# A pass over 50,000 nodes: three additions move from GpSimd to VectorE, one scaling from VectorE to ScalarE

## The edit

`dense_a` (x + bias) becomes the first instruction of VectorE's a1, `dense_t` (x1 + beta) becomes two additions in a3, and `dense_u` (+ x2) a second addition in b(2). The scaling of x1 leaves VectorE's a2 for a new part of ScalarE, `dense_x1`, with lag 0 and at the head of ScalarE's list; for it, `root` of the first norm also makes the negated, scaled mean (4 instructions in place of 2). GpSimd's `root` parts move one turn earlier. The buffers of the additions go away, and the waits move with them: in `dense_a4`, the wait for x2's buffer is now on b(2) of VectorE.

```diff
@@ -291,7 +291,7 @@
         st = sb("st", [P, 4, NT, 6])
         mvs = sb("mvs", [P, 4, 2, NT, 2])
         rs = sb("rs", [P, 4, 2, NT])
-        nmr = sb("nmr", [P, 4, NT])
+        nmr = sb("nmr", [P, 6, NT])
         half = sb("half", [P, NT])
 
         Hflat = H[:, :, :].rearrange("p j e -> p (j e)")
@@ -306,8 +306,8 @@
                   for n in range(2))
         at3 = 2 * 4 * NT * D
         same = Hflat[:, at3:at3 + 2 * ET * ET * P].rearrange("p (b n q) -> p b n q", b=2, n=ET * ET)
-        dx, da, dx1, dy, dt_, dx2, dxm, dx3 = (dense_buf(n) for n in (2, 2, 2, 2, 2, 2, 2, 2))
-        dsig, dT, du = dense_buf(3), dense_buf(3), dense_buf(2)
+        dx, da, dx1, dy, dx2, dxm, dx3 = (dense_buf(n) for n in (2, 2, 2, 2, 2, 2, 2))
+        dsig, dT = dense_buf(3), dense_buf(3)
         PS = [ctx.enter_context(nc.psum_tensor(f"ps{i}", [P, 512], fp32)) for i in range(8)]
 
         def bc(ap, n):
@@ -398,8 +398,7 @@
         s_asc = two("s_acc_rows_scattered")
         s_accp = sem("s_acc_padding")
         s_dl = two("s_nodes_loaded")
-        s_da_ = sem("s_dense_a")
-        s_dtt = sem("s_dense_t")
+        s_dX = sem("s_dense_x1")
         s_A = [sem(f"s_dense_A{n}") for n in range(5)]
         s_Bm = [sem(f"s_dense_B{m}") for m in range(3)]
         s_rd = [sem(f"s_dense_rstd{n}") for n in range(4)]
@@ -408,7 +407,6 @@
         s_dM = [sem(f"s_dense_product{m}") for m in range(3)]
         s_dS = [sem(f"s_dense_sigmoid{m}") for m in range(3)]
         s_dR = [sem(f"s_dense_rows_kept{m}") for m in range(3)]
-        s_du = sem("s_dense_x2_added")
         s_dN = sem("s_dense_x3")
         s_dx1 = two("s_x1_stored")
         s_dx3 = two("s_x3_stored")
@@ -431,8 +429,8 @@
         AGG = [4 + 1 + 2 + 2 * ET, ET + 1]
         XO = [ET, 1]
         Z1 = 2 + 2 * ET
-        DA1, DA2, DA3 = 2 * NT, 1 + NT + 2 * NT, NT + 2 + 2 * NT
-        DB = [1, 1, 1 + 2 * NT]
+        DA1, DA2, DA3 = 1 + 2 * NT, 1 + 2 * NT, NT + 3 + 2 * NT
+        DB = [1, 1, 2 + 2 * NT]
         mark = {}
         block = ctx.enter_context(nc.Block())
         N_LOADS = 26
@@ -739,20 +737,17 @@
             def dense_a1(g, b, r, first):
                 c = Chain(dve, s_A[0])
                 c.start(g, DA1)
-                hold(dve, s_da_, g + 1)
+                hold(dve, s_dl[b], r * 16 + 16)
+                if not first:
+                    hold(dve, s_dX, g - 1)
+                c.inc(v.tensor_tensor(da[:, b], dx[:, b], bc(bias_bc[:], NT), ALU.add))
                 stats(c, lambda i: da[:, b, i, :], NT, 0, b)
                 c.finish()
 
             def dense_a2(g, b, r, first):
                 c = Chain(dve, s_A[1])
                 c.start(g, DA2)
-                hold(dve, s_rd[0], g * 2 + 2)
-                hold(dve, s_A[0], g * DA1 + DA1)
-                if not first:
-                    hold(dve, s_dx1[b], r * 16)
-                    hold(dve, s_dtt, g - 1)
-                scale(c, lambda i: da[:, b, i, :], lambda i: dx1[:, b, i, :], NT, 0, b)
-                c.sync()
+                hold(dve, s_dX, g + 1)
                 if not first:
                     hold(dve, s_A[3], g - 1)
                 c.inc(v.tensor_tensor(dy[:, b], dx1[:, b], bc(bo_bc[:], NT), ALU.add))
@@ -767,8 +762,8 @@
                 scale(c, lambda i: dy[:, b, i, :], lambda i: dy[:, b, i, :], NT, 1, b)
                 c.sync()
                 c.link(v.tensor_tensor(dy[:, b], dy[:, b], bc(gam_bc[:], NT), ALU.mult))
-                hold(dve, s_dtt, g + 1)
-                c.inc(v.tensor_tensor(dy[:, b], dy[:, b], dt_[:, b], ALU.add))
+                c.link(v.tensor_tensor(dy[:, b], dy[:, b], dx1[:, b], ALU.add))
+                c.inc(v.tensor_tensor(dy[:, b], dy[:, b], bc(bet_bc[:], NT), ALU.add))
                 stats(c, lambda i: dy[:, b, i, :], NT, 2, b)
                 c.finish()
 
@@ -783,10 +778,10 @@
                             hold(dve, s_dN, g * NT - NT)
                     else:
                         hold(dve, s_Bm[m - 1], g * DB[m - 1] + DB[m - 1])
+                    c.inc(v.tensor_tensor(dxm[:, b], (dx2, dxm, dxm)[m][:, b], dsig[:, m], ALU.add))
                     if m == 2:
-                        hold(dve, s_du, g + 1)
-                    c.inc(v.tensor_tensor(dxm[:, b], (dx2, dxm, du)[m][:, b], dsig[:, m], ALU.add))
-                    if m == 2:
+                        c.sync()
+                        c.inc(v.tensor_tensor(dxm[:, b], dxm[:, b], dx2[:, b], ALU.add))
                         stats(c, lambda i: dxm[:, b, i, :], NT, 3, b)
                     c.finish()
                 return body
@@ -1170,10 +1165,20 @@
                                      ACT.Copy, scale=2.0).then_inc(s_dR[m], 1)
                 return turned, rows_out
 
+            def dense_x1(g, b, r, first):
+                hold(act, s_rd[0], g * 4 + 4)
+                if not first:
+                    hold(act, s_dx1[b], r * 16)
+                    hold(act, s_A[2], g * DA3 - DA3)
+                for i in range(NT):
+                    last = a.activation(dx1[:, b, i, :], da[:, b, i, :], ACT.Identity, scale=rs[:, 0, b, i:i + 1],
+                                        bias=nmr[:, 4 + b, i:i + 1])
+                last.then_inc(s_dX, 1)
+
             def dense_a4(g, b, r, first):
                 hold(act, s_rd[2], g * 4 + 4)
                 if not first:
-                    hold(act, s_du, g - 1)
+                    hold(act, s_Bm[2], g * DB[2] - DB[2])
                     hold(act, s_dT[0], g * 2 - 2)
                 for i in range(NT):
                     last = a.activation(dx2[:, b, i, :], dy[:, b, i, :], ACT.Identity, scale=rs[:, 2, b, i:i + 1],
@@ -1192,7 +1197,7 @@
             exps(0)
             act.wait_ge(s_agg[0], EG * AGG[0])
             (turned0, rows0), (turned1, rows1), (turned2, rows2) = (dense_m(m) for m in range(3))
-            skewed(act, [(turned0, 2), (turned2, 3), (rows0, 2), (rows2, 3), (turned1, 2), (dense_a4, 1), (rows1, 2),
+            skewed(act, [(dense_x1, 0), (turned0, 2), (turned2, 3), (rows0, 2), (rows2, 3), (turned1, 2), (dense_a4, 1), (rows1, 2),
                          (dense_scale, 3)])
             for q in range(2):
                 hold(act, s_cs[0][q], (PAIRS + 1 - q) * 16)
@@ -1699,7 +1704,7 @@
                 c.sync()
                 fetch(slot_of_node[:, :], None, lambda i: cur2[:, b, i:i + 1], cur, b, s_gmap[b])
 
-            def root(ready, count, out_sem, which, n, with_mean=False, nmr_second=False, squeeze=None):
+            def root(ready, count, out_sem, which, n, with_mean=False, nmr_at=0, squeeze=None):
 
                 per = 4 if with_mean else 2
 
@@ -1707,7 +1712,7 @@
                     c = Chain(pool, out_sem)
                     c.start(g, per)
                     w, u = (b, 0) if which is None else (which, b)
-                    at_ = 2 + b if nmr_second else b
+                    at_ = nmr_at + b
                     hold(pool, ready, g * count + count)
                     if squeeze is None:
                         c.link(q.tensor_scalar(rs[:, w, u, 0:n], mvs[:, w, u, 0:n, 1], LN_EPS, None, ALU.add))
@@ -1742,29 +1747,11 @@
             for b in range(2):
                 pool.wait_ge(s_scat[b], (PAIRS + 1 - b) * 64)
 
-            def dense_a(g, b, r, first):
-                hold(pool, s_dl[b], r * 16 + 16)
-                if not first:
-                    hold(pool, s_A[1], g * DA2 - DA2)
-                q.tensor_tensor(da[:, b], dx[:, b], bc(bias_bc[:], NT), ALU.add).then_inc(s_da_, 1)
-
-            def dense_t(g, b, r, first):
-                hold(pool, s_A[1], g * DA2 + DA2)
-                if not first:
-                    hold(pool, s_A[2], g * DA3 - DA3)
-                q.tensor_tensor(dt_[:, b], dx1[:, b], bc(bet_bc[:], NT), ALU.add).then_inc(s_dtt, 1)
-
             pool.wait_ge(s_agg[0], EG * AGG[0])
-            def dense_u(g, b, r, first):
-                hold(pool, s_Bm[1], g + 1)
-                if not first:
-                    hold(pool, s_Bm[2], g * DB[2] - DB[2])
-                q.tensor_tensor(du[:, b], dxm[:, b], dx2[:, b], ALU.add).then_inc(s_du, 1)
-
-            skewed(pool, [(dense_u, 4), (root(s_A[0], DA1, s_rd[0], 0, NT), 1), (look_up, 0),
-                          (root(s_A[2], DA3, s_rd[2], 2, NT, True, True), 2), (dense_a, 0),
-                          (root(s_A[1], DA2, s_rd[1], 1, NT), 1), (dense_t, 1),
-                          (root(s_Bm[2], DB[2], s_rd[3], 3, NT, True), 4)])
+            skewed(pool, [(root(s_A[0], DA1, s_rd[0], 0, NT, True, 4), 0), (look_up, 0),
+                          (root(s_A[2], DA3, s_rd[2], 2, NT, True, 2), 1), 
+                          (root(s_A[1], DA2, s_rd[1], 1, NT), 0), 
+                          (root(s_Bm[2], DB[2], s_rd[3], 3, NT, True), 3)])
             for g in (EG - 2, EG - 1):
                 b = g % 2
                 pool.wait_ge(s_gmap[b], (PAIRS + 1 - b) * 64)
@@ -1809,7 +1796,7 @@
                     hold(pool, s_z, g * Z1 - Z1)
```

(6 more changed lines are left out.)

## The program it belongs to

```python
x = _layernorm(x + _L0_gnn_ref(x, edge_weight, src, dst, ...), axis=-1)
x = _layernorm(x + _L1_gnn_ref(x, edge_index, ..., gamma, beta), axis=-1)
x = _layernorm(x + _L2_gnn_ref(x, edge_index, Ws, att_src, att_dst, bias), axis=-1)
x = _layernorm(x + _L3_gnn_ref(x, edge_index, edge_attr_64, ...), axis=-1)

def _L1_gnn_ref(...):          # its end
    out = out @ W_out + b_out
    out = out + x
    mu = jnp.mean(out, axis=-1, keepdims=True)
    var = jnp.var(out, axis=-1, keepdims=True)
    out = (out - mu) * jax.lax.rsqrt(var + LN_EPS) * gamma + beta

def _L2_gnn_ref(...):          # three rounds
    for m in range(Ws.shape[0]):
        x = x + jax.nn.sigmoid(_gat_conv(x, src, dst, Ws[m], att_src[m], att_dst[m], bias[m], n))
```

## Where the time went without the edit

| | |
|---|---|
| median of 3 runs | 5708.13 us (5690.53 to 5714.08) |
| profiled execution | 5710.08 us, span 5708.3 us |
| VectorE (DVE) busy | 3460.6 us, 61% |
| GpSimd (POOL) busy | 3937.9 us, 69% |
| ScalarE (ACT) busy | 1996.6 us, 35% |
| TensorE (PE) busy | 2459.8 us, 43% |

### Profiler output for the unedited kernel

How to read it: one execution, slowest core, us unless ns; L and a number is a source line. 1 busy time by engine, 2 the same in 40 slices (tenths; PEclk the granted TensorE clock), 3 DMA queues, 4 the chain that set the end, 5 groups by cost and what they waited for, 6 DMA issues and landing times. The chain is left out here.

```text
span 5708.3 us, 72935 instructions
## 1 busy us (share of the span) xinstructions
PE 2459.8 (43%) x13019; PEld 2062.9 (36%) x13019; DVE 3460.6 (61%) x12007; ACT 1996.6 (35%) x4948; POOL 3937.9 (69%) x4160
## 2 busy tenths in 40 slices
PE   4666000044454454446516664544200008888820
PEld 3666000044444444445415554434100005555520
DVE  1000857899889988736687657766544435555544
ACT  1111000056566566623215554434322222222256
POOL 5777775488888888746415557778677775676664
PEclk9999999977667667779856556666555558999965
DMA  2222012233333333322202226745433333333356
GB/s 68 72 72 72 8 46 72 81 120 144 132 138 142 132 141 141 128 77 78 57 13 87 87 92 209 228 154 171 144 111 112 113 94 60 59 60 61 59 154 219
DMA packets 326429, 600.07 MB, mean 105 GB/s; under 512 B 60813, under 2 KB 171830, under 8 KB 326324
## 3 DMA queue, kind: packets, MB, share of 16 engines
q1 hardware_dynamic: 228008, 460.18, 23.3%
q0 software_dynamic: 91296, 113.23, 9.9%
q10 hardware_dynamic: 7020, 25.60, 1.1%
HBM read 266.87 MB, written 335.97 MB: 106 GB/s over the span
## 5 line engine op out<-in xcount | busy, mean ns | idle before, releaser
L1075 ACT ACTIVATE work<-ps 128x512 f32<-128x512 f32 (+2 forms) x919 | 450.2, 531 | 950.4 <-PE ps L1368 264.8
L1819 POOL DMA_INDIRECT work<-t,gsrc x588 | 646.2, 1099 | 181.4 <-issue 169.1
L1470 PE MATMUL ps<-ident,H 128*128 128x128 f32 x1176 | 222.1, 351 | 1057.4 <-ACT H L1179 565.2
L1716 POOL TENSOR_TENSOR rs<-rs,half 128x8 f32<-128x8 f32 (+1 forms) x392 | 576.4, 1470 | 55.3 <-POOL rs L1713 0.2
L1470 PEld LDWEIGHTS ps<-ident,H 128*128 128x128 f32 x1176 | 177.0, 181 | 1089.2 <-issue 1064.4
L565 DVE BATCH_NORM_STATS2 st<-H 128x6 f32<-128x128 f32 x1960 | 402.4, 277 | 137.8 <-DMA H<-acc 111.2
L1713 POOL TENSOR_SCALAR rs<-mvs 128x8 f32<-128x8 f32 (+1 forms) x343 | 190.2, 555 | 418.4 <-DVE mvs L568 410.9
L1650 POOL DMA_INDIRECT work<-in_x,cur x392 | 371.3, 947 | 147.4 <-issue 109.5
L1907 POOL DMA_INDIRECT acc<-work,idx_add x196 | 308.0, 1571 | 187.1 <-issue 160.7
L1075 ACT ACTIVATE H<-ps 128x512 f32<-128x512 f32 (+1 forms) x392 | 224.0, 602 | 548.7 <-PE ps L1343 480.3
L1343 PE MATMUL ps<-wext,H 128*128 128x130 f32 x2352 | 391.5, 310 | 0.0
(11 more groups left out here) (321 smaller groups left out, 8550.2 us busy)
## 6 DMA issues: line engine op xcount, KB each, us to landing
t<-work SPq DMA_DIRECT2D x144, 520.0 KB
t<-H SPq DMA_DIRECT2D x96, 512.0 KB, 2.6
work<-t SPq DMA_DIRECT2D x84, 455.0 KB, 5.2
work<-t SPq DMA_DIRECT2D x147, 256.0 KB
sums_now<-work SPq DMA_DIRECT2D x84, 448.0 KB, 2.5
t<-work SPq DMA_DIRECT2D x56, 455.0 KB, 3.2
H<-in_x SPq DMA_DIRECT2D x48, 512.0 KB
acc<-H SPq DMA_DIRECT2D x48, 512.0 KB, 3.7
```

Source lines behind the costliest of these rows:

```text
L1075: a.activation(to, of, ACT.Copy).then_inc(sem_, 1)
L1470: last = t.transpose(PS[q][:, i * P:(i + 1) * P], xi, ident[:])
L1716: c.inc(q.tensor_tensor(rs[:, w, u, 0:n], rs[:, w, u, 0:n], half[:, 0:n], ALU.pow))
L1819: q.indirect_dma_start(out=got[:, n % 3, i, :], out_offset=None, in_=t2[k - 2][:, :], in_offset=bass.IndirectOffsetOnAxis(ap=gsrc[:, lo + ...
```

## Measured

New time over old: 1.0586, so slower.

The changed kernel takes 6034 us (median of 4, 6026 to 6040) beside 5699 us of the kernel before in the same runs: 1.0586 of its time, 95% interval 1.0552 to 1.0621, which is 335 us more. The profiled execution has a span of 6031.9 us.

A forecast was written before the change was run, and what follows sets the result against it. It took a ring of waits through the engines, not any engine's work, to bound the pass: terms sum to 33.9 us a group, 7.7 more, over 48 periods 370 us, giving 6078 us. Forecast 6070 us, between 5940 and 6135 us.

The forecast's parts named there:

- a ring of waits through the engines: In the pass, two waits of ScalarE for VectorE in the same turn close a longer ring: 33.9 us, 7.7 more a group.
- alone that would save time: 7 us of additions off GpSimd, 2.2 us of scaling off VectorE and fewer holds, against three added additions of 1.23 us.
- its sketch of a faster outcome: Both waits come out hidden and VectorE's own work sets the period: 22.2 us a group, 5516 us; chance of faster 0.06.
- `root` on GpSimd, to the start of x1's scaling: GpSimd's step after a1: 4.0 us, read from 1908.58 to 1914.28 less 1.7 that the wide addition still ran.
- turned tiles to b(0): From the end of x1's scaling to VectorE's b(0): 7.7 us, read from 1917.46 to 1925.12.
- TensorE's product in it may shrink or grow with its clock: TensorE's slow product inside the 7.7 us ahead of b(0) could get shorter or longer; no size given.
- The sum: Ring terms from the end of b(2): 33.9 us, 7.7 more a group; over 48 periods 370 us, giving 6078 us.

## Review

### Why the prediction was right

The prediction said that the pass is held by a ring of waits through the engines, that the change makes this ring longer although it takes work off the two busiest engines, and that a turn goes from 26.2 to 33.9 us: 6070 us in all. Measured were 6034 us, with turns of 26.8 and 34.2 us. The ring was right; two of its terms and the turn that it was compared with were off, and the errors partly cancelled.

**The main cause.** ScalarE takes its parts strictly in order, and the change puts two parts that wait for VectorE in the same turn ahead of work for which VectorE waits: the new scaling of x1 stands at the head of the list, and the scaling of x2, ahead of round 1's sigmoids, now waits for the end of b(2). VectorE's waits for sigmoids went from 1.5 to 11.0 us a turn, while its work fell by 2.2. With the scaling of x1 back on VectorE alone the kernel took 5834 us; with round 1's sigmoids ahead of the scaling of x2 alone, 5834 us; with both, 5712 us, level with the kernel before (1.0005, interval 0.9993 to 1.0018). So the two edits together bring back 322 of the 335 us. The exchange moves no work; putting x1's scaling back takes its 3.2 us of work out of the ring along with its wait, so the 200 us there are not the wait's alone. The `root` parts, which the change moves one turn earlier in GpSimd's list, stayed there in the level kernel too and aren't the cause either. With the order and the work kept and only the wait of the scaling of x2 moved forward, to the last reader of its buffer, the kernel took 1.0387 of before in place of 1.0586, 2.4 us less a turn. Each of the two edits alone takes 200 us away, and the sum of the two is more than both together bring, since at 27.3 us a turn another ring takes over, that of the kernel before: b(2), `root` of the last norm on GpSimd, the scaling of x3, turned tiles, product, sigmoids, b(0), a2, b(2).

**That the additions on VectorE would by themselves save time** was said in the prediction ("alone that would save time"). This missed. With both edits in and all three additions on VectorE nothing was saved against the kernel before. Nor was anything lost, so the additions alone don't explain the loss. VectorE no longer loses time beside GpSimd's wide additions (the wide additions of the sigmoids took 1788 ns in the mean before and 1215 ns after), but the ring of the kernel before holds the turn at 27.3 us, with the second addition of b(2), 1.3 us, now inside it. The prediction had seen that this ring and not VectorE's work set the turn, and yet its sketch of a faster outcome took VectorE's own work, 22.2 us a turn, as the bound; the nearest kernel that was run came to 27.3. In the changed kernel the additions aren't free either: with beta's, which lies beside the ring, left out, the kernel took 6029 us, 5 us less, and the wait behind it grew by the same 1.33 us a turn; but those of a1 and b(2), 1.3 us each, are 2.6 of the 34.1 us below. No run left these out.

**The terms of the ring**, from the end of b(2), in us (of VectorE's parts, a1, a2 and a3 make the sums and statistics of the first three norms, b(0), b(1) and b(2) add the sigmoids of the three rounds):

| step | forecast | after |
|---|---|---|
| scaling of x2, then sigmoids of round 1 | 4.5 | 4.6 |
| b(1) | 1.2 | 1.15 |
| a1, now with its addition | 3.6 | 3.7 |
| `root` on GpSimd, to the start of x1's scaling | 4.0 | 5.1 |
| scaling of x1 | 3.2 | 3.1 |
| turned tiles to b(0) | 7.7 | 6.7 |
| b(0) | 1.2 | 1.1 |
| a2, without its scaling | 3.6 | 3.6 |
| b(2), with its second addition | 4.9 | 5.0 |
| sum | 33.9 | 34.1 |

Two terms missed, by 1.1 and 1.0 us, and it was luck that they cancelled. `root` was taken too short: two of its small instructions on 8 elements a partition took 1.11 and 1.14 us, where the same two of another `root` in that turn took 0.25 and 0.20 us with VectorE idle, because they fall beside wide instructions of a3 on VectorE with two inputs. (Its first instruction went the other way, from 1.21 us in the turn that the forecast was read from to 0.26.) The Trainium skill's "SBUF — State Buffer", sections "Who interferes with whom" and "Summary: rules for kernel authors", says that an instruction of VectorE with two inputs in SBUF contends with one of GpSimd that reads SBUF, and that the later one is fully blocked until the first ends. The traces agree in both directions: before, b(1) took 2.88 us instead of 1.23 beside a GpSimd addition that had started 0.54 us ahead of it; after, `root`'s two small instructions start 0.22 and 0.15 us behind a wide instruction of VectorE and end within 0.1 us of its end.

The way from the turned tiles to b(0) was taken too long. The prediction had said that TensorE's product in it may shrink or grow with its clock, and it shrank: in the turn that the 7.7 us were read from, the granted clock stood at 0.50 (1.2 GHz) until 1.0 us before b(0), and the last two groups of products took 1.51 and 1.04 us; in the turn after, it was back at 1.00 (2.4 GHz) 2.1 us before b(0), and they took 0.91 and 0.61 us. That makes up the 1.0 us. From the end of the scaling ahead of it, this way took between 6.0 and 7.7 us in the mid-pass turns before, and the forecast had one of the longest; after, it took 6.6 us in nearly all of them.

**The total.** The sum put 370 us on the kernel before, and 335 were measured. 26.2 us a turn is the mean over the whole pass, with the short first turns in it, where mid-pass turns took 26.8 us. By its own terms the prediction should have had 7.1 us a turn in place of 7.7, which is 29 us less, and 7.4 were measured. Over 48 turns 7.4 would give 355 us, but the pass grew by 330, since the turns at its ends didn't grow so: the first two took 17.1 and 23.9 us after, 19.3 and 23.5 before.

**What the busy times would have said.** The Trainium skill's "Perfetto Trace Analysis", section "Identifying Performance Opportunities", says that kernels are generally improved by improving the most-contended engine, the one with the highest occupancy. In this pass that was VectorE (899 of 1000 us) and GpSimd (877). The change brought them to 642 and 523, and the pass took 330 us longer. In this case the measurement speaks against the rule: with all engines in one ring, the time went by the ring.

### What to carry to other kernels

Where every engine walks a fixed list of parts over several groups, write down the ring before moving a part: from one part back to itself, through whatever releases each step, with the durations of the trace. A part that waits for the same turn belongs behind the entries of its engine's list that others are waiting for; here the exchange of two entries of ScalarE's list (round 1's sigmoids ahead of the scaling of x2) was worth 200 us, and a wait for the last reader of a buffer instead of the end of its chain about 113 us. Read the period from mid-pass turns, not from the first start to the last.

### What the runs showed of the hardware

- A wait can be nearly free when it moves an instruction out of a collision. In the kernel before with a later wait for the scaling of x2, VectorE waited 4.5 us a turn at the new place and about 1.1 us less at the old one, and its busy time fell by 2.8 us, since b(1) (1.23 us in place of 2.88) and the scalings of a3 (2.29 in place of 4.18) no longer ran beside GpSimd's wide additions; the kernel became 0.5% slower.
- GpSimd's short instructions suffer as well as VectorE's: 0.25 and 0.20 us on 8 elements a partition became 1.11 and 1.14 us beside VectorE's wide instructions with two inputs.
- TensorE's mean granted clock in the pass was 0.70 before and 0.65 after, with TensorE busy 481 and 375 of 1000 us. The lower mean didn't lengthen the ring in the turns shown: the way from turned tiles to b(0) took 6.7 us after and 7.7 before, because the clock was back at 1.00 2.1 us before b(0) started and not 1.0 us before it. TensorE had stood idle for 12.7 us ahead of the turning after the change and for 10.3 us before it; what brought the clock back earlier is open.
